# Rows of edges on the partitions in the projection stage of a graph kernel, and half of its counting rows made by ScalarE

**Trace summary.** How to read it: one execution, slowest core, us unless ns; L and a number is a source line. 1 busy time by engine, 2 the same in 40 slices (tenths; PEclk the granted TensorE clock), 3 DMA queues, 4 the chain that set the end, 5 groups by cost and what they waited for, 6 DMA issues and landing times. The chain is left out here.

```text
span 3196.6 us, 62014 instructions
## 1 busy us (share of the span) xinstructions
PE 3057.0 (96%) x19327; PEld 2708.8 (85%) x19327; DVE 2335.3 (73%) x6661; ACT 1743.0 (55%) x3081; POOL 1681.2 (53%) x1131
## 2 busy tenths in 40 slices
PE   6999999949599999999999999999999999999996
PEld 2888888837499889889889899999999989998996
DVE  7566565647477777777777777777777777777776
ACT  1332222212256666666666666666666666666665
POOL 4455455323456556555565565555655655556552
PEclk8999999969799999999999999999999999999998
DMA  3333333156212112111111111111111111111111
GB/s 104 108 113 113 109 110 112 61 108 207 60 33 58 45 45 57 45 46 56 45 57 44 45 57 45 46 55 46 56 45 45 57 45 46 55 45 57 44 45 42
DMA packets 154603, 208.75 MB, mean 65 GB/s; under 512 B 64168, under 2 KB 113514, under 8 KB 154500
## 3 DMA queue, kind: packets, MB, share of 16 engines
q1 hardware_dynamic: 121584, 157.24, 17.2%
q0 software_dynamic: 32928, 50.34, 5.3%
HBM read 169.28 MB, written 77.92 MB: 77 GB/s over the span
## 5 line engine op out<-in xcount | busy, mean ns | idle before, releaser
L1369 ACT ACTIVATE p_a<-p_a,b_c 128x512 f32<-128x512 f32 (+1 forms) x784 | 512.6, 654 | 727.4 <-PE p_a L1302 715.1
L1416 DVE TENSOR_TENSOR a_lo<-p_a,a_hi 128x512 fp32r<-128x512 f32 (+1 forms) x784 | 538.4, 687 | 437.3 <-ACT a_hi L1375 412.4
L1316 PE MATMUL p_f<-w_hi,a_hi 128*128 128x256 f32 x3136 | 789.5, 284 | 6.7 <-DVE t_sb L1427 1.0
L1318 PE MATMUL p_f<-w_lo,a_hi 128*128 128x256 f32 x3136 | 781.9, 282 | 0.0
L1251 POOL DMA_INDIRECT z<-attn_rows,slot x392 | 397.6, 1014 | 462.5 <-ACT z L1360 341.1
L1316 PEld LDWEIGHTS p_f<-w_hi,a_hi 128*128 128x128 f32 x3136 | 590.1, 188 | 48.3 <-issue 16.2
L1297 PE MATMUL p_a<-h_hi,w_hi 128*128 128x512 f32 x1568 | 618.9, 395 | 0.7 <-ACT h_hi L1404 0.7
L1298 PE MATMUL p_a<-h_hi,w_lo 128*128 128x512 f32 x1568 | 614.4, 392 | 0.0
L1318 PEld LDWEIGHTS p_f<-w_lo,a_hi 128*128 128x128 f32 x3136 | 589.4, 188 | 28.2
L1261 POOL TENSOR_TENSOR x<-xt,be_r 128x1024 f32<-128x1024 f32 x98 | 235.7, 2405 | 528.4 <-DVE r L1531 528.4
L1375 ACT ACTIVATE a_hi<-p_a 128x512 fp32r<-128x512 f32 (+1 forms) x784 | 467.7, 597 | 72.0 <-ACT p_a L1369 0.4
(11 more groups left out here) (193 smaller groups left out, 5081.5 us busy)
## 6 DMA issues: line engine op xcount, KB each, us to landing
xt<-in_x_dram SPq DMA_DIRECT2D x97, 512.0 KB, 4.2
out_dram<-o SPq DMA_DIRECT2D x97, 512.0 KB, 4.9
got<-in_edge_attr_dram SPq DMA_DIRECT2D x24, 512.0 KB, 3.9
vt<-edge_rows SPq DMA_DIRECT2D x24, 512.0 KB, 4.8
attn_rows<-y SPq DMA_DIRECT2D x24, 512.0 KB, 3.1
z<-attn_rows,slot POOLq DMA_INDIRECT x392, 2.5
key_bc<-key_row SPq DMA_DIRECT2D x24, 256.0 KB, 3.9
high_bc<-high_row SPq DMA_DIRECT2D x24, 128.0 KB, 3.2
```

What stands on the lines that cost most here:

```text
L1316: pe.matmul(acc, tile, w2_hi[:, f, :], start=(f == 0 and j % 2 == 0), stop=False, skip_group_check=True)
L1318: pe.matmul(acc, tile, w2_lo[:, f, :], start=False, stop=False, skip_group_check=True)
L1369: act.activation(p_a[s][:, 0:n], p_a[s][:, 0:n], ACT.Gelu, bias=b1_c[:, f:f + 1]).then_inc(n_a32, 1)
L1416: dve.tensor_tensor(a_lo[:, s, 0:n], p_a[s][:, 0:n], a_hi[:, s, 0:n].bitcast(F32), ALU.subtract).then_inc(n_alo, 1)
```

**Old kernel.**

| what | value |
|---|---|
| time, median of 3 runs | 3199.76 us (3199.54 to 3200.0) |
| profiled execution, its own time | 3198.34 us |
| its span | 3196.6 us |
| granted TensorE clock over the span | 0.979 |
| TensorE busy (matmuls) | 3057.0 us, 96% |
| VectorE busy | 2335.3 us, 73% |
| ScalarE busy | 1743.0 us, 55% |
| GpSimd busy | 1681.2 us, 53% |

**Computes.**

```python
q_input = concat([h_n[src], edge_attr], -1)      # 12500 edges x 512, float32
kv_input = concat([h_n[dst], edge_attr], -1)
Q = q_input @ Wq_w + Wq_b                        # x 256
KV = kv_input @ Wkv_w + Wkv_b                    # x 512: K and V
scores = sum(Q.reshape(-1, 4, 64) * K.reshape(-1, 4, 64), -1) / sqrt(64)
attn = softmax of scores over the edges of one src
out = segment_sum(attn * V, src, 50000) @ Wo_w + Wo_b
h = layernorm(h_n + out)
h = layernorm(h + gelu(h @ ffn1_w + b) @ ffn2_w + b)
return layernorm(x + h)
```

**Change tried.**

- Q, K and V are all computed with edges on the partitions, one column (128 edges) at a time: 12 matmuls of 256 columns for Q, 12 of 512 for K and V together. Two banks each for Q and for K and V.
- The biases are written into those banks by ScalarE ahead of the products, which all accumulate; 12 matmuls at the start prepare the four banks.
- VectorE multiplies Q and K of a column, and a reduction over the 64 features of a head makes the scores of two columns at a time. The 16 score matmuls of a group go, and the factor 1/8 moves to the next stage. ScalarE copies V to the rows.
- In the counting, ScalarE makes one_high for every second four columns, as relu(1 - (iota - high)^2), instead of VectorE.
- The low parts of the Q and the K/V weights are made by VectorE at counts 24 and 30, instead of by GpSimd.
- The first group's turns come at counts 34 to 54 instead of 40 to 80, and its first two columns are projected between counts 62 to 93.

```diff
+        def by_scalar(i):
+            return i < T // J * J and i // J % 2 == 1
...
-            weight_low(0)
-            weight_low(1)
...
+            def rows_of(g, j, bank, w_hi, w_lo, parts, done, only):
+                u = g % 2
+                for i in only:
+                    k, c = parts[i]
                     there = NC * g + TURNS.index(c) + 1
                     pe.wait_ge(e_hi, there)
                     pe.wait_ge(e_lo, there)
+                    hi, lo = in_hi[:, u, c, j * P:(j + 1) * P], in_lo[:, u, c, j * P:(j + 1) * P]
+                    pe.matmul(bank, hi, w_hi[:, k, :], start=False, stop=False, skip_group_check=True)
+                    pe.matmul(bank, hi, w_lo[:, k, :], start=False, stop=False, skip_group_check=True)
+                    mm = pe.matmul(bank, lo, w_hi[:, k, :], start=False, stop=(i == len(parts) - 1),
+                                   skip_group_check=True)
+                    if i == len(parts) - 1:
+                        mm.then_inc(done, 1)
+            def queries(g, j, only=range(4)):
+                if j < columns_of(g):
+                    t = g * J + j
+                    pe.wait_ge(e_bq, t + 1)
+                    rows_of(g, j, p_q[t % 2][:, 0:D], wq_hi, wq_lo, ((0, 0), (1, 1), (2, 4), (3, 5)), e_q, only)
+            def keys_values(g, j, only=range(4)):
+                if j < columns_of(g):
+                    t = g * J + j
+                    pe.wait_ge(e_bkv, t + 1)
+                    rows_of(g, j, p_kv[t % 2][:], wkv_hi, wkv_lo, ((2, 4), (3, 5), (0, 2), (1, 3)), e_kv, only)
...
             def count(i, first):
                 slot = i % RING8
                 pe.wait_ge(s_one, i + 1)
+                if by_scalar(i):
+                    pe.wait_ge(s_oneh, i // J // 2 + 1)
                 pe.matmul(p_seen[:, 0:LOWS], one_high[:, slot, :], one_low[:, slot, :], start=first, stop=True,
                           skip_group_check=True).then_inc(s_hist, 1)
...
+            for bank in (*p_q, *p_kv):
+                mm = pe.matmul(bank[:, 0:P], ident[:], ident[:], start=True, stop=True)
+                pe.matmul(bank[:, P:2 * P], ident[:], ident[:], start=False, stop=True, skip_group_check=True)
+                mm = pe.matmul(bank[:, 2 * P:4 * P], ident[:], tri[:].unsqueeze(1).to_broadcast([P, 2, P]),
+                               start=False, stop=True, skip_group_check=True)
+            mm.then_inc(e_clear, 1)
             for t in range(T):
                 count(t, t == 0)
-                if t >= 40 and t % 8 == 0 and (t - 40) // 8 < NC:
-                    turn(0, (t - 40) // 8)
+                if t >= 34 and (t - 34) % 4 == 0 and (t - 34) // 4 < NC:
+                    turn(0, (t - 34) // 4)
+                if t == 62:
+                    pe.wait_ge(s_wlo, 2)
+                for j in range(2):
+                    at = t - 62 - 16 * j
+                    if 0 <= at < 4:
+                        queries(0, j, (at,))
+                    elif 4 <= at < 16 and at % 3 == 0:
+                        keys_values(0, j, (at // 3 - 2,))
...
+            turn(1, 0)
+            find_k(0, 0)
+            turn(1, 1)
+            queries(0, 2)
+            turn(1, 2)
+            find_k(0, 1)
+            keys_values(0, 2)
+            turn(1, 3)
+            find_k(0, 2)
+            queries(0, 3)
+            turn(1, 4)
+            keys_values(0, 3)
+            turn(1, 5)
+            find_k(0, 3)
+            for g in range(1, NGE):
+                queries(g, 0)
+                turn_next(g, 0)
                 if g - 2 == W_AT[0]:
                     shift_bias(g)
+                keys_values(g, 0)
                 find_k(g, 0)
+                turn_next(g, 1)
+                queries(g, 1)
+                turn_next(g, 2)
+                keys_values(g, 1)
                 find_k(g, 1)
+                turn_next(g, 3)
+                queries(g, 2)
+                turn_next(g, 4)
+                keys_values(g, 2)
                 find_k(g, 2)
+                turn_next(g, 5)
+                queries(g, 3)
+                keys_values(g, 3)
...
+            def query_bias(t):
+                if t < T:
+                    act.activation(p_q[t % 2][:, 0:D], bq_r[:], ACT.Copy).then_inc(e_bq, 1)
+            def query_rows(t):
+                if t < T:
+                    act.wait_ge(e_q, t + 1)
+                    if t >= 2:
+                        act.wait_ge(e_qk, t - 1)
+                    act.activation(q_sb[:, t % 2, :], p_q[t % 2][:, 0:D], ACT.Copy).then_inc(e_qs, 1)
+                    act.wait_ge(e_qs, t + 1)
+                    query_bias(t + 2)
+            def key_value_bias(t):
+                if t < T:
+                    if t >= 2:
+                        act.wait_ge(e_vo, t - 1)
+                    act.activation(p_kv[t % 2][:], bkv_r[:], ACT.Copy).then_inc(e_bkv, 1)
+            def value_rows(t):
+                g, j = t // J, t % J
+                b = g % KEEP
+                act.wait_ge(e_qk, t + 1)
+                if j == 0 and g >= KEEP:
+                    act.wait_ge(e_scat[b], scat_count(g - KEEP))
+                act.activation(row[:, b, j, 0:D], p_kv[t % 2][:, D:2 * D], ACT.Copy).then_inc(e_vo, 1)
...
+            def highs(q):
+                c, slot = q // 2 % 2, q * J % RING8
+                for j in range(J):
+                    t = q * J + j
+                    a = act.activation(far[:, c, j, :], iota_h[:], ACT.Square, bias=high_n[:, t:t + 1])
+                a.then_inc(s_far, 1)
+                if q * J >= RING8:
+                    act.wait_ge(s_hist, q * J + J - RING8)
+                act.wait_ge(s_far, q // 2 + 1)
+                act.activation(one_high[:, slot:slot + J, :], far[:, c, :, :], ACT.Relu, bias=1.0,
+                               scale=-1.0).then_inc(s_oneh, 1)
+            act.wait_ge(s_st, 16)
+            act.activation(wq_hi[:], staged("q"), ACT.Copy).then_inc(s_whi, 1)
+            act.wait_ge(s_col, 6)
+            act.wait_ge(s_iota, 4)
+            for q in (1, 3, 5):
+                highs(q)
+            act.wait_ge(s_stw, 16)
+            act.activation(wkv_hi[:], staged("kv"), ACT.Copy).then_inc(s_whi, 1)
+            act.wait_ge(s_small, 16 * (3 + len(columns) + len(broadcasts)))
+            act.wait_ge(e_clear, 1)
+            for t in range(2):
+                query_bias(t)
+                key_value_bias(t)
+            for q in range(7, T // J, 2):
+                highs(q)
+                if q in (9, 11, 13):
+                    high(0, q - 9)
+                    high(0, q - 8)
...
+                value_rows(t - 1)
                 seen_k(g, 0)
+                query_rows(t)
+                key_value_bias(t + 1)
+                places(g - 1)
+                high_next(g, 0)
+                keys_out(g)
+                value_rows(t)
                 seen_k(g, 1)
+                high_next(g, 1)
+                query_rows(t + 1)
+                key_value_bias(t + 2)
+                high_next(g, 2)
+                if columns_of(g) > 1:
+                    value_rows(t + 1)
                 seen_k(g, 2)
+                high_next(g, 3)
+                if columns_of(g) > 2:
+                    query_rows(t + 2)
+                key_value_bias(t + 3)
+                high_next(g, 4)
+                if columns_of(g) > 2:
+                    value_rows(t + 2)
                 seen_k(g, 3)
+                high_next(g, 5)
+                if columns_of(g) > 3:
+                    query_rows(t + 3)
+                key_value_bias(t + 4)
...
-                dve.tensor_scalar(one_low[:, slot, :], iota_l[:], low_c[:, t:t + 1], None, ALU.is_equal)
+                op = dve.tensor_scalar(one_low[:, slot, :], iota_l[:], low_c[:, t:t + 1], None, ALU.is_equal)
+                if by_scalar(i):
+                    op.then_inc(s_one, 1)
+                    return
...
+                if t in (24, 30):
+                    n = (24, 30).index(t)
+                    dve.wait_ge(s_whi, n + 1)
+                    hi, lo = wts[w_order[n]]
+                    dve.tensor_tensor(lo[:], staged(w_order[n]), hi[:].bitcast(F32), ALU.subtract).then_inc(s_wlo, 1)
+                if t >= 38 and (t - 38) % 4 == 0 and (t - 38) // 4 < NC:
+                    low(0, (t - 38) // 4)
...
+            def multiply(t):
+                j = t % J
+                dve.wait_ge(e_qs, t + 1)
+                dve.wait_ge(e_kv, t + 1)
+                dve.tensor_tensor(qk[:, j, :], q_sb[:, t % 2, :], p_kv[t % 2][:, 0:D], ALU.mult).then_inc(e_qk, 1)
+            def scores(g, i):
                 b, w = g % KEEP, min(2, columns_of(g) - 2 * i)
                 if w <= 0:
                     return
+                dve.wait_ge(e_qk, g * J + 2 * i + w)
                 if g >= KEEP:
                     dve.wait_ge(e_scat[b], scat_count(g - KEEP))
+                dve.tensor_reduce(row[:, b, 2 * i:2 * i + w, D:D + HEADS],
```

(196 more changed lines are left out.)

38 lines of the change are left out of this document (removed).

**Forecast.** TensorE's matmuls were taken to bound the groups, VectorE the counting. Gains of 39 (scores), 1 (last group), 9 (counting) and 10 us (up to the second group) make 59, less 3 for waits: 3143 us, between 3131 and 3160.

**Effect.** The kernel now needs 1.5% less time.

| kernel | median us | against the kernel before of the same chip |
|---|---|---|
| before | 3199.65 | |
| changed | 3150.44 (3148.46 to 3151.76) | 0.9846, interval 0.9829 to 0.9863 |

The changed kernel is 49.2 us faster, 1.5%. I had forecast 3143 us, between 3131 and 3160.

The account below looks back on a forecast made before the run.

Parts of the forecast that it names:

- The projections cost the same: In the groups: 48 matmuls of 512 columns and 48 of 256 per group before and after, 0.23 us and about half that.
- ScalarE's new work: In the groups: bias writes and row copies add about 7 us per group, roughly 13 us of a group of 21.5.
- the loop over two banks: TensorE-ScalarE-VectorE-ScalarE-TensorE: if TensorE waited 0.7 us per column, 98 columns cost 69 us, 3209 us; slower given 0.03.
- 3 us for waits: Allowance for waits from ScalarE's extra work in the groups, set against the 59 us gain.
- The counting ends 9 us earlier: Counting: 7 us stretch goes, about 4 us added to VectorE, 8 us of one_high tiles removed, 2 us taken off.
- 7 - 4 = 3: Counting: 7 us beside GpSimd's weight work goes, about 4 us of the same work moves to VectorE.
- 8.4 us of projections hide under the counts: Before the second group: two projected columns, about 8.4 us, now lie under the counting, where TensorE was half idle.
- the 10 forecast: Counting's end to second group's queries, 28.7 us before: 10 us less, from two projected columns (8.4) and first group's scores (1.7).
- TensorE was half idle: In the counting: TensorE's idle time was to take two projected columns, about 8.4 us.
- The later stages stay as they were: After the groups: the rest of the kernel is as before, with no gain or loss.

**Why the forecast held, and where its parts were off.**

**The main cause.** Of the 49 us, 37 come from the groups, where TensorE is as good as never idle, and they come because the score matmuls of a group are gone. The profile listed 16 of them in a full group, two for each of the source's eight, with 2 moving columns each, and each loaded 128x128 float32 weights (Q times K of one column of edges) first: 16 took 1.70 us, 0.106 us each. This was shown by taking 14 of the 16 out of the old kernel and changing nothing else: it became 38.1 us faster (3161.9 us), and its groups took 21.60 us each, as in the changed kernel (21.62), against 23.19. The new layout with the old counting gave nearly the same, 3164.0 us, from the other side. The section on LDWEIGHTS of the Trainium skill's page "TensorE: Matmul & The Clock Gate" prices a weight load by its columns, columns / 1.2 in ns, which gives an estimate of 107 ns for 128. The spacing of these matmuls agrees, 0.106 us; the profile's rows of the loads, which overlap, say 0.19 us each. That the load is what spaces them was not tested by itself.

**The projections cost the same (right).** The forecast said that 48 matmuls of 512 columns and 48 of 256 stay, with another operand held still. The spacings stayed 0.23 and 0.12 us. That TensorE ran at full clock in all of the groups before had one small exception: from 147.6 to 150.6 us its granted clock was 0.53.

**ScalarE's new work and the loop over two banks (right in size, for another reason).** I allowed 3 us for waits, and named the loop from TensorE over ScalarE and VectorE back as the way to a slower kernel. With that allowance the groups were to gain 37 us, and they gained 36.6. But the waits were not there: between 80 and 590 us TensorE's matmuls waited 1.1 us in all for other engines; its weight loads ahead of a find had short pauses of the issue, at most 0.3 us each. What took the 3 us is 0.13 us in each group, the difference between the 1.70 us of scores and the 1.57 us by which a group became shorter. That the sum came out so close is in this part luck. ScalarE worked 11.5 us in a group of 21.6, up from 6.8, where I had said 13 and 7 more.

**The counting ends 9 us earlier (mis-sized: 6.2).** The mechanisms were right. GpSimd's weight work put back moved the scan by 5.4 us, where I had 7 - 4 = 3 (one VectorE tile of 0.24 us lay 7.42 us beside it); ScalarE's tiles put back on VectorE moved it by 6.4, where I had 8. In both, the first count also began 1.4 to 1.5 us later than in the changed kernel, for no reason that the edit gives, so the parts alone are nearer to 4 and 5. What I had not put in the sum is that the two columns projected between the counts take the lead from VectorE: from the first projection to the scan TensorE was busy 14.79 of 14.83 us, 36 counts at 0.41 us, hardly quicker than VectorE's 0.43 before. With the columns taken out of the counting the scan came 2.4 us earlier. All of the new counting together moved the scan by 7.1 us, and 0.9 of it was lost again, where I had allowed 2, to the matmuls that prepare the four banks (65.24 us with them and the old counting, 64.31 without): they let the first count start at 16.2 to 16.4 us instead of 13.71.

**8.4 us of projections hide under the counts (wrong in size: about 3).** From the scan to the second group the change gained 8.5 us of the 10 forecast, but 2.4 us of that had been paid ahead of the scan. "TensorE was half idle" was true of the counting before, but the change itself had shortened VectorE's part of it, so that much less idle time was left. With the two columns moved behind the counts the second group began only 2.8 us later in the profile, and the median was 3.6 us longer. Behind the scan the changed kernel gave back two more pieces. With no projections left to fill the time, TensorE stood idle 1.69 us for the first find, against 0.71 us with the columns there. And it then ran at half clock: 24 matmuls took 5.07 us at a granted clock of 0.51 (those of 256 columns spaced 0.21 us), against 2.87 us at 1.00 for the same ones with the columns behind the counts. 2.4 + 1.0 + 2.2 us given back and 2.8 won make the 8.4.

**The later stages stay as they were (right; the profile was 3.5 us off).** The source is the same but for one scaling, yet from the next stage's start to the end the changed kernel took 3.5 us longer in its profile. With the two columns moved behind the counts, and the same source from the next stage on, that stretch took 2535.5 us, as in the kernel before (2535.6), against 2539.1. So the 3.5 us are no cost that the change must pay. 2.8 us of them lie ahead of the node part (187.2 against 184.4 us). The same stretch of the attend stage, 10 us long and 51.34 us apart, in the changed kernel and the one before (window, busy us of TensorE, its weight loads, VectorE, ScalarE, GpSimd; the number behind them is the granted clock):

```profile
642.00:652.00 10.00, 10.00 (x34) 7.12 (x34) 5.26 (x6) 2.17 (x4) 3.32 (x2) 0.67 0.56 60
```

```profile
693.34:703.34 10.00, 10.00 (x42) 7.95 (x42) 6.58 (x8) 2.10 (x4) 3.30 (x2) 0.84 0.60 108
```

TensorE is busy in both, at a granted clock of 0.67 against 0.84: it went to 2.4 GHz later. The other variants of the changed kernel needed 185.1 to 186.8 us for the stretch ahead of the node part, whatever was edited. So the moment at which the clock rises, which differs between executions, explains part of it; that it explains all, and that the changed kernel always draws a late one, was not shown.

**What to carry to other kernels.**

When one engine never idles in a stage, price each of its instructions by the spacing of starts in the timeline: matmuls of two columns with weights of their own cost almost as much as the 256-column ones next to them (0.106 us against 0.12), and one float32 matmul of the source can be two of them, and a reduction on an engine with room can take their place. When work is moved under a stretch "where the engine is half idle", size the idle time of the stretch after the change, not before it. The parts that shorten the stretch and the work put under it compete. And compare the start of the first affected instruction before reading a difference of a few us: here 1.4 us of it lay ahead of the edit.

**What the runs showed of the hardware.**

- A matmul with float32 operands is listed as two, each with its own weight load: with one score matmul left of a group's eight in the source, 25 in all, the profile lists 50. The projections, whose operands are of the type fp32r, are listed once.
- Elementwise operations of GpSimd on two tiles stopped VectorE's one-input bf16 operation for as long as they ran: 7.42 us for a tile of 0.24 us. Something like the reverse was in the changed kernel: while VectorE subtracted two tiles in SBUF (2.29 us), an indirect DMA that GpSimd issues in 0.97 us elsewhere took 3.77 us. The section on the two separate sides in the Trainium skill's page "SBUF — State Buffer" calls the port pair of the two "an **exclusive lock**, not a bandwidth split". The first row agrees. The second agrees if issuing an indirect DMA counts as an operation that needs the pair, which no run here tested apart.
- The clock shows in a few microseconds: the same 24 matmuls took 5.07 us at a granted clock of 0.51, after TensorE had stood idle 1.69 us, and 2.87 us at 1.00, after 0.71 us.
- Executions of one kernel differed by up to 6 us, mostly with the granted clock of the span: with the columns behind the counts 3148.72 us at 0.981 and 3153.2 to 3155.0 us at 0.978 to 0.979; the changed kernel 3148.46 us at 0.980 and 3150.1 to 3151.8 us at 0.978. (The old kernel without 14 of its 16 score matmuls had 3161.97 us at 0.981 and 3161.75 at 0.979.) A part of 3 us is not to be read from three or four times.
